# Masking the own-block part of the turned probabilities on VectorE from PSUM, in a windowed attention and mixture-of-experts kernel

### What is the reference?

```python
q = rope(rmsnorm(q, q_norm_w)); k = rope(rmsnorm(k, k_norm_w))      # 16 heads of 32
mask = (q_idx >= k_idx) & (q_idx - k_idx <= WINDOW - 1)             # WINDOW = 256
scores = jnp.einsum('bqhd,bkhd->bhqk', q, k) * (1.0 / np.sqrt(HD))
scores = jnp.where(mask[None, None, :, :], scores, jnp.float32(-jnp.inf))
probs = jax.nn.softmax(scores, axis=-1)
o = jnp.einsum('bhqk,bkhd->bqhd', probs, v).reshape(b, s, h)
x = layernorm(x + o @ Wo)
x = layernorm(x + ffn(x))                                           # the longer second phase
```

### Which lines change?

The multiplication with `own_T` leaves Pool. VectorE makes it for heads 0 and 1 right behind its copy, from the same PSUM bank, and for heads 2 and 3 behind its second masked maximum of the step, once ScalarE has copied them. TensorE waits for these readers before it writes either bank again.

```diff
-            def own_part(n):
-                for pair, copied in ((0, probT_dve), (1, probT_act)):
-                    wait(pool, copied, n + 1)
-                    wait(pool, pv_mm, n)
-                    heads = slice(2 * pair, 2 * pair + 2)
-                    nc.gpsimd.tensor_tensor(probT[:, heads, 2, :], probT[:, heads, 0, :], own_T.unsqueeze(1).to_broadcast([P, 2, P]), ALU.mult).then_inc(own_made, 1)
...
-                if has(n // 4):
-                    own_part(n)
...
                 wait(dve, own_made, 2 * n)
-                nc.vector.tensor_copy(probT[:, 0:2, 0:2, :], probT_ps[0][:, 0, :].rearrange("p (h w t) -> p h w t", h=2, w=2)).then_inc(probT_dve, 1)
+                turned = probT_ps[0][:, 0, :].rearrange("p (h w t) -> p h w t", h=2, w=2)
+                nc.vector.tensor_copy(probT[:, 0:2, 0:2, :], turned).then_inc(probT_dve, 1)
+                nc.vector.tensor_tensor(probT[:, 0:2, 2, :], turned[:, :, 0, :], own_T.unsqueeze(1).to_broadcast([P, 2, P]), ALU.mult).then_inc(own_made, 1)
+
+            def own_second(n):
+
+                wait(dve, probT_act, n + 1)
+                turned = probT_ps[1][:, 0, :].rearrange("p (h w t) -> p h w t", h=2, w=2)
+                nc.vector.tensor_tensor(probT[:, 2:4, 2, :], turned[:, :, 0, :], own_T.unsqueeze(1).to_broadcast([P, 2, P]), ALU.mult).then_inc(own_made, 1)
...
                     masked_max(s, g, 1)
+                if has(n // 4):
+                    own_second(n)
...
                     if pair:
                         wait(pe, probT_act, n)
+                        wait(pe, own_made, 2 * n)
...
                 if behind:
                     wait(pe, probT_dve, n + 1)
+                    wait(pe, own_made, 2 * n + 1)
```

### Where does the old version spend its time?

One profiled execution on the slowest core, in us unless ns is written; L12 is line 12 of the kernel. 1 busy time (PEld: TensorE's weight loads), 2 busy tenths in 40 slices (PEclk: granted clock), 3 DMA queues, 4 the chain that ended last, 5 costly groups with the idle time before them and its releaser, 6 DMA issues.

```text
span 1143.6 us, 19457 instructions
## 1 busy us (share of the span) xinstructions
PE 1078.9 (94%) x7063; PEld 857.4 (75%) x7063; DVE 706.9 (62%) x1100; ACT 560.9 (49%) x1191; POOL 387.0 (34%) x529
## 2 busy tenths in 40 slices
PE   4799999999999968999999999999999999999995
PEld 3577777777777748888777777777777888878884
DVE  4697878777778741565465555565554575465465
ACT  3566666666666531332356666666663243332330
POOL 2777887687787720000001111110102221012012
PEclk8899999999999985898999999999999999999998
DMA  5102111111111005132589999999987474175132
GB/s 195 30 24 57 30 31 30 42 48 31 30 31 48 20 19 165 56 111 74 200 294 355 358 364 366 365 362 368 359 287 221 129 243 125 46 225 169 58 111 74
DMA packets 123678, 175.78 MB, mean 154 GB/s; under 512 B 10592, under 2 KB 64224, under 8 KB 123584
## 3 DMA queue, kind: packets, MB, share of 16 engines
q1 hardware_dynamic: 117904, 155.92, 41.8%
q0 software_dynamic: 5680, 18.62, 5.1%
HBM read 155.90 MB, written 18.61 MB: 153 GB/s over the span
## 4 chain that ended last, share of the span: by engine, by line
PE 55%; DVE 4%; DMA 1%; issue 1%; ACT 1%; SPq 0%; POOLq 0%; POOL 0%; DVEq 0%; ACTq 0%
PE down_ps L1352 9%; PE gate_ps L1292 3%; PE gate_ps L1294 3%; PE gate_ps L1293 3%; PE up_ps L1294 3%; PE up_ps L1292 3%; PE up_ps L1293 3%; PE down_ps L1308 3%; PE down_ps L1310 3%; PE down_ps L1309 3%; PE gate_ps L1333 3%; PE up_ps L1251 2%; PE gate_ps L1334 2%; PE gate_ps L1335 2%; PE up_ps L1333 2%; PE up_ps L1335 2%
## 5 line engine op out<-in xcount | busy, mean ns | idle before, releaser
L864 POOL DMA_INDIRECT rows<-x_dram,token_i x39 | 37.8, 970 | 362.0 <-PE gate_ps L1319 254.8
L1165 DVE TENSOR_TENSOR gu_lo<-e_raw,gu_hi 128x1408 fp32r<-128x1408 f32 x78 | 126.6, 1623 | 50.3 <-ACT gu_hi L935 50.0
L310 ACT ACTIVATE prob<-score_ps,nbias 128x256 f32<-128x256 f32 x256 | 119.6, 476 | 9.2 <-DVE nbias L407 8.8
L935 ACT CAST gu_hi<-e_raw 128x1408 fp32r<-128x1408 f32 x78 | 106.6, 1367 | 29.1 <-DMA e_raw<-in_We_gu 26.9
L247 POOL TENSOR_TENSOR probT<-probT,masks 128x256 f32<-128x256 f32 x128 | 97.2, 780 | 66.2 <-DVE probT L428 66.1
L1352 PE MATMUL down_ps<-ed_raw,y 128*128 128x512 f32 (+1 forms) x234 | 106.9, 593 | 0.6 <-ACT y L955 0.6
L1113 DVE TENSOR_TENSOR work<-work,up_ps 128x512 f32<-128x512 f32 x44 | 30.2, 687 | 117.3 <-PE up_ps L1294 113.1
L496 PE MATMUL proj_ps<-wqkv_lo,xT_hi 128*128 128x512 f32 x192 | 86.4, 450 | 15.7 <-DVE wqkv_lo L385 9.9
L407 DVE TENSOR_REDUCE nbias<-score_ps 128x2 f32<-128x512 f32 x128 | 88.5, 691 | 4.4
L915 ACT ACTIVATE work<-gate_ps 128x512 f32<-128x512 f32 x44 | 26.3, 598 | 120.0 <-PE gate_ps L1294 119.8
L318 ACT COPY probT<-probT_ps 128x512 f32<-128x512 f32 x64 | 37.5, 587 | 92.8 <-PE probT_ps L530 92.8
(11 more groups left out here) (193 smaller groups left out, 2852.9 us busy)
## 6 DMA issues: line engine op xcount, KB each, us to landing
e_raw<-in_We_gu SPq DMA_DIRECT2D x78, 704.0 KB, 9.9
ed_raw<-in_We_down SPq DMA_DIRECT2D x39, 512.0 KB, 6.7
raw_ring<-in_Ws_gu SPq DMA_DIRECT2D x58, 256.0 KB, 4.1
wd_raw<-in_Ws_down SPq DMA_DIRECT2D x44, 256.0 KB, 3.6
expert_rows<-rows SPq DMA_DIRECT2D x39, 256.0 KB, 11.1
gu_raw<-in_Ws_gu SPq DMA_DIRECT2D x30, 256.0 KB, 3.9
ed_raw<-in_We_down SPq DMA_DIRECT2D x39, 192.0 KB, 9.2
xT_in<-in_xT SPq DMA_DIRECT2D x16, 256.0 KB, 2.7
```

The lines of the kernel that those rows point to most:

```text
L310: nc.scalar.activation(prob[:, g % 2, h, :], score_ps[:, h, 0:2 * P], ACT.Exp, bias=nbias[:, s % 2, head:head + 1], scale=1.0, accum_out=r ...
L935: nc.scalar.copy(e_hi[:, part, :], src).then_inc(e_hi_made, 1)
L1165: nc.vector.tensor_tensor(e_lo[:, part, :], src, e_hi[:, part, :].bitcast(FP32), ALU.subtract).then_inc(e_lo_made, 1)
```

### How long did it take before?

| | us |
|---|---|
| median of 3 runs | 1146.53 (1141.86 to 1148.76) |
| profiled execution | 1145.41, span 1143.6 |
| busy: TensorE matmuls | 1078.9 (94%) |
| busy: VectorE | 706.9 (62%) |
| busy: ScalarE | 560.9 (49%) |
| busy: Pool | 387.0 (34%) |
| Pool, L247, 128 instructions | 97.2, 780 ns each |

### What was predicted before the run?

The prediction took TensorE to bound the steady attention phase, busy 157.13 of 160.00 us. Its terms summed as 1146.5 + 9.6 - 6.6 + 2.5 = 1152 us, expected between 1143 and 1166.

### What happened to the run time?

The edit cost 0.77% of the run time.

The changed kernel takes 1153.58 us (median, 1150.57 to 1155.63); the kernel before, in the runs beside it, 1144.86 us. The ratio is 1.0077, with a 95% interval from 1.0057 to 1.0097: a small, certain loss of about 9 us. The profiled execution took 1153.12 us, its span 1151.3 us.

A forecast was written before the change was run, and what follows sets the result against it.

The forecast's parts named there:

- TensorE sets the time in the steady blocks: Steady part of the attention phase: TensorE busy 157.13 of 160.00 us, VectorE 126.16, Pool 127.57.
- The wait for Pool that goes: Once per block of four steps, TensorE's 0.41 us wait before the matmuls with the values disappears: 6.6 us gained.
- The first multiply lies on the path: At each step's identity load, TensorE goes on at 229.47 instead of 229.32: 0.15 us in 64 steps, 9.6 us lost.
- The first two blocks, 2.5 us: VectorE, busy 20.94 of 23.00 us there, can't wholly hide 3.3 us more in each block: 2.5 us lost together.
- The danger named for the other side: VectorE 93% busy, delays adding up from step to step: at worst 0.5 us a step, about 1170 us.
- The rival named for a gain: Identity load absorbs the 0.15 us and the wait for Pool goes everywhere: 1141 us; no chance of its own given.

### Why was the prediction right in its sum and wrong in its terms?

The prediction said 1152 us and the kernel takes 1153.58. But two errors of about 10 us, of opposite sign, cancelled in it, and that was luck. (The attention goes through blocks of 128 queries, each in four steps of four heads; the steady blocks are 3 to 14.) Point by point:

**TensorE sets the time in the steady blocks: right.** It was busy 157.13 of 160 us before. After the change it is idle at one place of a block, where it waits for VectorE to leave the PSUM bank.

**The wait for Pool that goes, 16 x 0.41 us = 6.6 us: right, and close in size.** The second step of a block fell from 6.27 to 5.79 us; 0.47 us in each of 13 blocks is 6.1 us. With only one of the two multiplies moved it falls as far, to 5.78 us, and that kernel takes 1139.22 us, 0.9938 (0.9916 to 0.9961) of the kernel before.

**The first multiply lies on the path and costs 0.15 us in each of 64 steps, 9.6 us: wrong, it costs nothing.** This was the biggest term of the sum. The third and fourth step of a block take 5.79 us with it, against 5.78 and 5.80 without. The prediction compared the end of the multiply with the start of the identity's weight load, and took this start for the moment at which TensorE needed the bank. It is not. In the fourth step of a block of the changed kernel:

```profile
228.71 0.41 DVE L420 TENSOR_TENSOR probT<-probT_ps,masks 128x256 f32<-128x256 f32 x1
...
229.01 0.40 PE L498 MATMUL proj_ps<-wqkv_hi,xT_lo 128*128 128x512 f32 x1
...
229.19 0.42 PEld L503 LDWEIGHTS probT_ps<-ident,qk 128*128 128x128 f32 x4 [0.22 <-issue]
229.25 0.60 PE L503 MATMUL probT_ps<-ident,qk 128*128 128x128 f32 x4
```

The matmul of the turned tile starts 0.24 us after that of the projection ahead of it. Before the change it was 0.24 us too, in the first step of a block:

```profile
229.31 0.40 PE L498 MATMUL proj_ps<-wqkv_hi,xT_lo 128*128 128x512 f32 x1
229.32 0.59 PEld L503 LDWEIGHTS probT_ps<-ident,spread 128*128 128x128 f32 x4
...
229.55 0.60 PE L503 MATMUL probT_ps<-ident,spread 128*128 128x128 f32 x4
```

Only the weight loads moved: they began 0.01 us after the start of the projection's last matmul and now begin 0.18 us after it, which is 0.07 us after the multiply's end, and the four of them take 0.42 us where they took 0.59. The Trainium skill, page "TensorE: Matmul & The Clock Gate", section "Step-by-step: what each phase is for", says that TensorE pulls weight loads ahead of the matmuls still in flight; by that rule, the start of a load says little of when it is due, and the trace agrees with these 0.17 us. The slack at the hand-over is 0.35 to 0.41 us by three measurements: a second multiply there makes every step 0.31 us longer, to 6.10 us, and the kernel 1162.46 us, so 0.35 us of the 0.66 us of the two is hidden; the other two measurements are of the collision below. One multiply of 0.33 us just fits.

**What the prediction did not have, and the main cause of the loss: Pool's difference of v now collides with VectorE's spread copy, the SBUF-to-SBUF copy of the reciprocals once a block.** In the changed kernel Pool has nothing to do ahead of this subtraction and starts it as soon as v is there, 0.50 us before VectorE begins the copy. The copy takes 1226 ns instead of 427. VectorE's copy of the turned probabilities comes late by as much, then the multiply, and only then may TensorE use the bank: the first step of each block is 0.74 us longer. One added wait, which holds Pool's subtraction until the spread copy is done, brings the copy back to 427 ns, the first step to 5.79 us, and the kernel from 1153.58 to 1143.64 us, with every multiply still on VectorE. So the collision is worth 9.9 us here (10.8 us between the two traces). The other way round, with the kernel before and only this subtraction moved ahead on Pool, the copy takes 1227 ns in the steady part, the first step grows by 0.39 us and the kernel takes 1150.45 us, 1.0052 (1.0029 to 1.0075) of before. The two numbers, 0.39 and 0.74 us, differ by about the multiply of 0.33 us: the collision uses up the slack that would have hidden it. The slack is 0.80 - 0.39 = 0.41 us by the one and 0.80 + 0.33 - 0.74 = 0.39 us by the other.

How the two instructions exclude each other, the traces show in the times alone. Wherever Pool's difference began first, in 14 blocks of the changed kernel and 15 of the kernel with only this subtraction moved ahead, the copy ended 0.27 to 0.30 us after Pool's instruction, whether Pool led by 0.05 us (the copy took 1.53 us) or by 0.72 us (1.23 us). Where the copy led, by 0.11 us, it took 0.43 us. The Trainium skill, page "SBUF — State Buffer", section "SBUF: two separate sides", says that one pair of ports is shared by Pool and VectorE under an exclusive lock, for VectorE in its two-port modes or with two inputs in SBUF against a Pool instruction that reads SBUF, and that whichever starts first holds it for its whole instruction. The traces agree, in the 1226 ns here against 427 ns with Pool idle and in the end that follows Pool's. The same reading fits oT_lo, a subtraction of two SBUF tiles that took 1171 ns on average, against 682 ns for xT_lo, a subtraction of two SBUF tiles of the same size: in steady blocks it ended 0.55 us after the Pool instruction under which it began, where it took 1.22 us (the changed kernel) and where it took 0.85 us (only the first multiply moved), and in the last two blocks of both kernels, with no Pool instruction beside it, it took 0.68 to 0.69 us. But it took 1148 ns before as well and was not tried by itself, so it is no part of the loss that is shown.

**The first two blocks, 2.5 us: right in kind, too low.** They are 4.2 us longer (49.26 to 53.45), and 3.3 us longer with the collision taken away. With half of the added work they are 2.15 us longer. VectorE is busy 21.63 of 23 us there, and in that stretch (50 to 73 us) TensorE waits 3.1 us for VectorE's copy before it writes the bank again, against 1.5 us before. The last block added 1.06 us more, both with and without the collision, at a granted clock of 0.90 as before; it was not in the sum. That load on VectorE is the cause in these blocks is read from the busy times and from the run with one multiply; it was not isolated further.

**The danger named for the other side, delays that add up because VectorE is nearly full: did not come** in the steady blocks. VectorE carries 146.21 of 160 us with the collision removed, and all four steps take 5.79 us. The rival named for a gain, a hand-over that is absorbed and no more wait for Pool, at 1141 us, describes what the mechanism does without the collision (1143.64 us), and with half the change (1139.22 us).

The sum by what was measured, over the 63 steps: in blocks 2 to 14, -0.47 us each for the wait on Pool, -6.1; +0.74 us each in blocks 3 to 14 and +1.12 in block 2, +10.0; blocks 0 and 1 +4.2; the last block +1.1; together +9.2, against 9.1 read from the traces and 8.7 between the medians.

### What carries over to other kernels?

Work taken off an engine lets the rest of its list start earlier. Before moving it, see what was waiting behind it and what that will now run beside; between Pool and VectorE, an SBUF-to-SBUF copy of VectorE beside a Pool instruction took 1226 ns instead of 427. A single wait that keeps the two apart can be worth more than the work that was moved.

The start of a weight load was not the time at which TensorE needed it here. Measure the slack of a hand-over by the distance of the matmuls around it, in a step with the added work and in one without.

A total that comes out right doesn't show that its terms are: compare the traces step by step.

### What did the runs show of the hardware that was not expected?

- A VectorE copy of 128x512 float32 from SBUF to SBUF took 427 ns with Pool idle, and 1226 ns where a Pool subtraction of 128x512 had begun 0.50 us earlier, and 1.53 us where that had begun 0.05 us earlier. The recorded duration includes what looks like the wait: the engine counts as busy for all of it.
- Pool's instruction lengthened too, from 1.29 to 1.44 us. It began while VectorE's normalisation from SBUF, 231.71 to 232.25, was still running; that this is the reason is read from the timeline alone. Where Pool began during the spread copy instead, 0.11 us after its start, it took 1.45 us.
- Four weight loads of 128x128 took 0.59 us in one step and 0.42 us in another, with no difference in the time of the matmuls that they serve.
